# Where the write of the attention rows stands among the ten value transfers

### What is the reference?

```python
att = softmax(einsum('bhwc,oc->bhwo', gn(x), w_qkv) * scale)       # 4 heads x 9 x 9 for each pixel
v   = einsum('pij,bnpj->bnpi', w_v, patches(gn(x)))                # 9 values of 128 channels for each pixel
out = einsum('bhnpq,bhnqd->bhnpd', att, v)                         # 9 outputs for each pixel
y[.., di:di+H, dj:dj+W] += out[p]                                  # p = 3*di + dj: folded back onto the image
x   = x + einsum('bhwc,oc->bhwo', y, w_proj)
...
x   = x + conv3x3(sign(bn(gn(x))), sign(W) * mean(abs(W)))
```

### Which lines change?

The write of the attention rows, with its wait for `alo_done`, stood behind the ten value transfers of an even step. It now stands between the fourth and the fifth of them.

```diff
                             sp.wait_ge(vlo_done, 3 * s)
                             for t in range(TILES):
+                                if t == 4:
+                                    sp.wait_ge(alo_done, s)
+                                    sp.dma_start(a_d[half][1:W + 1], a_s[:, half].rearrange("p k r l d -> p (k r l d)")).then_inc(s_wa[half], 16)
                                 j0, j1 = int(t == 0), JT - int(t == TILES - 1)
                                 p0 = TILES * j0 + t - 1
                                 sp.dma_start(vt[K2 * j0:K2 * j1, half, t].rearrange("k r c -> k (r c)"),
...
                             if u % 2 == 0 and valid(i, u, -1):
                                 load_values(i, u)
-                                sp.wait_ge(alo_done, s)
-                                half = place(i, u, -1)[0] // 2
-                                sp.dma_start(a_d[half][1:W + 1], a_s[:, half].rearrange("p k r l d -> p (k r l d)")).then_inc(s_wa[half], 16)
```

### What did one profiled run look like?

The page is one execution under the profiler, slowest core; times in us unless marked ns, Lnnn a source line. Parts: engine busy times, 40 slices in busy tenths (PEclk is TensorE's granted clock), DMA queues, the critical chain, the costliest instruction groups (busy, mean ns, idle before and its releaser), DMA issues. The chain is left out here.

```text
span 3484.7 us, 158867 instructions
## 1 busy us (share of the span) xinstructions
PE 2853.2 (82%) x64859; PEld 2591.0 (74%) x64859; DVE 2372.5 (68%) x3770; ACT 1459.3 (42%) x2220; POOL 1914.4 (55%) x2452
## 2 busy tenths in 40 slices
PE   7778788878888888878887878888888888768887
PEld 3367778877777877777877878777778777657777
DVE  9866666666666666656665656666666666569998
ACT  4454444444444444444444444444444444311121
POOL 1055655555565655556655556665555665525555
PEclk9899998999999998999998999999899999879999
DMA  6467667776777777767767777777777777636665
GB/s 240 171 166 194 180 189 196 194 192 182 187 189 194 194 193 194 194 184 191 194 187 187 192 192 196 196 188 187 191 188 195 196 194 192 187 96 176 177 176 161
DMA packets 629673, 650.85 MB, mean 187 GB/s; under 512 B 46560, under 2 KB 461220, under 8 KB 625064
## 3 DMA queue, kind: packets, MB, share of 16 engines
q1 hardware_dynamic: 629160, 642.58, 67.9%
HBM read 188.34 MB, written 152.06 MB: 98 GB/s over the span
## 5 line engine op out<-in xcount | busy, mean ns | idle before, releaser
L675 PE MATMUL ps_y<-band,vt 117*64 117x45 f16 (+1 forms) x40960 | 914.7, 209 | 436.8 <-issue 253.5
L675 PEld LDWEIGHTS ps_y<-band,vt 117*64 117x64 f16 x40960 | 851.8, 122 | 511.7 <-issue 288.7
L734 ACT ACTIVATE v_s<-ps_v 128x768 f16<-128x768 f32 x768 | 621.4, 809 | 1231.0 <-PE ps_v L641 1228.8
L807 DVE TENSOR_TENSOR v_s<-ps_v,v_s 128x768 f16<-128x768 f32 x768 | 721.4, 954 | 509.5 <-ACT v_s L734 507.1
L641 PE MATMUL ps_v<-wv_h,xn 128*128 128x128 f16 x9216 | 973.6, 229 | 18.3 <-issue 10.2
L641 PE MATMUL ps_v<-wv_l,xn 128*128 128x128 f16 x4608 | 876.5, 229 | 3.6 <-issue 3.5
L887 POOL TENSOR_TENSOR an<-e,ri 128x648 f32<-128x648 f32 x256 | 481.1, 1879 | 715.3 <-issue 556.5
L641 PEld LDWEIGHTS ps_v<-wv_h,xn 128*128 128x128 f16 x9216 | 780.8, 103 | 51.0 <-issue 9.4
L862 POOL TENSOR_TENSOR a_s<-an,a_s 128x648 f16<-128x648 f32 x256 | 376.0, 1469 | 393.3 <-ACT a_s L762 391.1
L641 PEld LDWEIGHTS ps_v<-wv_l,xn 128*128 128x128 f16 x4608 | 473.6, 103 | 28.4 <-issue 7.3
L780 DVE TENSOR_REDUCE mx<-ps_l 128x36 f32<-128x324 f32 x512 | 252.0, 492 | 337.8 <-PE ps_l L651 337.4
(11 more groups left out here) (179 smaller groups left out, 3383.2 us busy)
## 6 DMA issues: line engine op xcount, KB each, us to landing
vt<-v_s SPq DMA_DIRECT2D x1024, 234.0 KB
band<-a_scratch SPq DMA_DIRECT2D x1664, 50.6 KB
a_scratch<-a_s SPq DMA_DIRECT2D x128, 648.0 KB, 5.5
vt<-v_s SPq DMA_DIRECT2D x256, 216.0 KB
xc<-in_x SPq DMA_DIRECT2D x32, 1024.0 KB, 4.8
x_in<-in_x SPq DMA_DIRECT2D x256, 128.0 KB, 4.1
x_scratch<-x_s SPq DMA_DIRECT2D x256, 128.0 KB, 4.5
x<-x_scratch SPq DMA_DIRECT2D x128, 256.0 KB, 2.9
```

The costliest lines, as they stand in the source:

```text
L675: last = pe.matmul(o[:, col:col + hi - lo, r:r + 3], vt[0:KT, slot // 2, t, row, 64 * h:64 * h + 64], win[:, h, l, lo:hi, :], start=tile = ...
L734: act.activation(vp[:, :, :, 0, :], ps_v[(u + g) % 2][:, 0:768].rearrange("p (q h d) -> p q h d", q=3, d=HD), ACT.Copy).then_inc(vhi_done, 1)
L807: dve.tensor_tensor(vp[:, :, :, 1, :], ps_v[(u + g) % 2][:, 0:768].rearrange("p (q h d) -> p q h d", q=3, d=HD), vp[:, :, :, 0, :], ALU.su ...
```

### How fast was the old version?

| what | before |
|---|---|
| three runs | 3469.11, 3485.4, 3498.94 us |
| profiled execution: own time, span | 3486.44 us, 3484.7 us |
| TensorE: matmul busy, granted clock | 2853.2 us (82%), 0.925 |
| VectorE, ScalarE, GpSimd busy | 2372.5 us (68%), 1459.3 us (42%), 1914.4 us (55%) |
| DMA queue of SyncE: moved, share of the 16 engines' span | 642.58 MB, 67.9% |

### Did it help?

The kernel now needs 5.9% less time.

With the write between the fourth and the fifth value transfer the kernel takes 3279.95 us (median of four runs, 3268.47 to 3286.54) against 3487.19 us before: a ratio of 0.9406, 95% interval 0.9357 to 0.9456, or 207 us less. The profiled execution has a span of 3281.7 us (3484.7 before) and a granted TensorE clock of 0.953 (0.925).

What follows compares the result with a forecast made beforehand. The prediction took SyncE's loop of issues to set the pace, with TensorE having slack. From 3485 us it took the 252 us wait and gave back 50 us: 3283 us, 8 times in 10 between 3215 and 3390.

Steps and rivals of the forecast that it cites:

- what is removed: At the bands, SyncE's wait for the write's landing, 252.4 us in all, 2.0 us per pair, should all but vanish.
- no new wait for the attention rows: At the write's new place, no added wait for GpSimd: low halves written at 1504.4 us, fifth value transfer at about 1514.3.
- TensorE has the slack: Before the band product, TensorE's 436.8 us of idle time exceed the 252 us, so it does not become the limit at once.
- The way to a slower kernel: Bands land over 2.4 us later per pair, TensorE waits longer than SyncE gained: about 3535 us; slower by over 1%: 0.06.
- what is given back: Per pair, 0.4 us lost, 50 us in all, to bands landing later and SyncE sometimes waiting for TensorE and x1.

### Why was the prediction right?

The prediction was 3283 us with a range of 3215 to 3390, and the kernel takes 3279.95 us (3487.19 before, ratio 0.9406).

**The main cause.** SyncE issues all transfers of the attention stage in a fixed order, and this order, 22.45 us per pair of steps, was the pace: between its issues there was one gap of size, the one for the landing, and TensorE stood idle for 436.8 us before its band product. In this order SyncE stood still for 252.4 us, 2.0 us per pair, until the write of the attention rows, issued last of the values, had landed (5.5 us after its issue). With six value issues behind the write the landing is covered and the wait is gone from the trace; the pair takes 20.86 us. Two runs show that the wait is the main cause and not the place of the write among the transfers. With the write left in its new place but its landing awaited two transfers later, 237.9 us of wait came back and the kernel took 3438.77 us, 159 us of the gain lost; at most the rest, some 45 us, can lie in the place. With the write only two transfers from the end instead of six it took 3290.92 us, nearly the whole gain.

**Right: what is removed.** The prediction took the whole wait of 252 us out. The trace after has no line of it.

**Right: no new wait for the attention rows.** The prediction read from the timeline that GpSimd finished the low halves some 10 us before the new place comes up. No wait for the attention rows (`a_s`) is among SyncE's after the change. The margin is smaller than was read, since SyncE now comes earlier: 7.4 us in a pair of the trace after, 5.4 us in the median and 1.3 us at the least over the pairs between 300 and 2680 us.

**Right: TensorE has the slack.** The prediction set 436.8 us of idle time against 252 us. After the change 273.4 us are left. The way to a slower kernel that it named, bands that land so late that TensorE waits longer than SyncE gained, did not come up: TensorE's idle time before the band product fell by 163 us.

**Right in size, wrong in mechanism: what is given back.** The prediction gave back 0.4 us per pair, 50 us in all, "so the bands should land later; and SyncE, less late, will sometimes meet its waits for TensorE (y_done) and for x1". About 0.35 us per pair came back (1.94 us of gap gone, 1.59 us gained), but in neither of those ways. TensorE's waits that the trace puts down to the band loads fell from 182.6 to 87.2 us; SyncE's wait for the band product is 0.9 us (0.8 before), and for x1 14.8 us (16.3 before). So the 50 us were the right size for the wrong reasons, and that the forecast came within 4 us of the measured time is in part luck. What grew are SyncE's issues themselves: the ten value issues from 10.16 to 10.67 us, the write's from 0.95 to 1.09. An issue is not a fixed price. The lines for the value issues between 300 and 2700 us (ns min/median/max), before and after:

```profile
L580 SPq DMA_DIRECT2D vt<-v_s x1067: 797/835/2434, 299.8 to 2699.2; - x178
```

```profile
L583 SPq DMA_DIRECT2D vt<-v_s x1150: 797/854/2444, 305.0 to 2698.5; - x192
```

Half of them are near the least price of 0.80 us and some take three times that. That the load on the DMA engines stretches them is shown by halving the bytes of the values with the same issues in the same order: the kernel with the change went from 3279.95 to 3001.42 us and ten value issues from 10.67 to 9.23 us, while the cheapest issue stayed at 0.797 us. The same is why the gain is not proportional to the wait removed: with a single transfer behind the write the wait halved, from 252.4 to 110.8 us, yet the kernel gained only 45 us (3437.94 us), since SyncE's issues grew by 0.7 us per pair, most of it right behind the write.

**What it left out.** TensorE's busy time fell by 50 us with the same instructions, as its granted clock rose from 0.925 to 0.953. Three stretches of the trace of before show what a stall does to the clock, here the one of 7.78 us that ended at 1513.65:

```profile
1510.00:1511.00 1.00, 0.00 (x0) 0.00 (x0) 0.00 (x0) 0.00 (x0) 1.00 (x1) 0.85 0.77 132
1511.00:1512.00 1.00, 0.00 (x0) 0.00 (x0) 0.00 (x0) 0.00 (x0) 1.00 (x2) 0.50 0.90 121
...
1516.00:1517.00 1.00, 1.00 (x11) 1.00 (x12) 0.00 (x0) 0.00 (x0) 0.00 (x0) 0.50 0.92 289
```

The columns are the stretch, its length, busy time and count of TensorE's matmuls, weight loads, VectorE, ScalarE and GpSimd, then PEclk (the share of TensorE's full clock that was granted), the DMA share and GB/s. TensorE had no matmul from 1506 on; the clock fell to 0.50, the lower level of 1.2 GHz, within the slice from 1510, and the first 80 matmuls after the stall took 2.35 us where 80 of the same shape at full clock, at 1430.64, take 1.66. It was at 0.50 still in the slice from 1516, with TensorE busy, and at 1.00 from 1518 to 1520. The Trainium skill ("TensorE: Matmul & The Clock Gate", Part 1) states that the array's clock is throttled by default and released by activity; the trace agrees. This does not add to the gain as a term of its own, since TensorE was not the pace: SyncE's pairs alone sum to it (1.59 us times 127 is 202 us).

**What sets the pace now.** SyncE's order together with the load on the DMA engines, as far as two runs tell. With the two stores of x1 per pair issued by ScalarE, 2.0 us of issues left SyncE and the pair got 0.65 us shorter (3189.71 us); with half of the bytes it got 2.2 us shorter. The Trainium skill ("DMA: Bandwidth & Descriptors", section "Issuing engines are not separate DMA queues") says that issuing from several engines saves only the issue time, as all run on the same 16 DMA engines. The 90 us of that run agree with a saving of this kind: 0.65 us per pair is about a third of the issue time that was moved. Whether another split of the value transfers over the DMA engines would help was not tried.

### What carries over to other kernels?

If one queue issues everything in order and waits in it for one of its own writes to land, put that write as far ahead of the wait as the independent issues allow; here two issues behind it brought 192 us and six brought 207, which the spread of the runs does not tell apart. Read the gap in the issuing queue's timeline and the slack of the engine that follows it: here the wait's total was 252.4 us, that engine's idle time exceeded it, and the gain was 207. From such a total take off something for issues that grow when the DMA engines no longer get their pause.

### What was not expected of the hardware?

The time of one issue on SyncE's queue follows the backlog of the DMA engines. A value transfer of 234 KB costs 0.80 us at least and 0.85 in the median. The last six of a pair take 6.51 us in the mean before, with the 648 KB write behind them, and 7.03 us with the change, with it ahead of them; so the write adds some 0.09 us to each, and most of what lies above the median is there without it. With a single transfer behind the write, that transfer takes 1.41 us in the mean, against 0.86 before. An x1 store of 128 KB costs 0.42 us in the mean behind the bands, 0.73 us right behind the write before, and 1.44 us behind the write and one value transfer.

In the gap ahead of the bands the DMA engines had run nearly dry. Two stretches of the trace of before, during the value issues and behind the wait for the landing, with the columns as above:

```profile
1509.00:1520.00 11.00, 6.35 (x183) 6.11 (x184) 1.70 (x4) 2.11 (x4) 2.54 (x2) 0.69 0.83 210
1526.00:1527.00 1.00, 0.78 (x13) 0.78 (x13) 0.97 (x2) 0.00 (x0) 0.00 (x0) 1.00 0.11 23
```

The DMA share is 0.83 in the first and 0.11 in the second. The Trainium skill ("DMA: Bandwidth & Descriptors", section "Why a DMA increments its semaphore by 16 and not by 1") says that a transfer that SyncE issues runs on the largest number of engines, at most 16, that divides the slowest dimension of both its sides. Most value transfers have 13 there on one side and 117 on the other, so by that rule they run on 13 of 16 engines, an estimate of 0.81; the 0.83 of the trace, which also holds an x load, is consistent with it. The band loads have 9, by the same estimate 0.56, where the stretch from 1505 to 1509 us, which holds an x1 store too, shows 0.65; no run here separates that.
